# Sixteen expert tiles moved into the drain of the attention groups

## The diff under test

The first 16 expert tiles ("phase A") get a table, input buffers (`er_a`) and output buffers (`eo_a`) of their own; they are whole tiles of rows of the groups 0 to 11. Their table is computed by VectorE in three parts at step 17, and each engine executes its part of them at fixed places of the steps 18, 19 and 20. The 53 tiles that are left ("phase B") follow with a second table, computed behind the last instruction of phase A on VectorE. Phase A uses one bank for turned tiles (bank 6) and one for the second product (bank 7), phase B two each, as before. The rings of phase B have 8 output buffers and 8 store semaphores, where there were 4.

```diff
+NA = 16
+NB = NX - NA
+        FILL = {(NG + 2, 1): (0,), (NG + 2, 3): (1,), (NG + 3, 1): (2, 3), (NG + 3, 3): (4, 5), (NG + 4, 3): tuple(range(6, NA))}
+        def filled(body, u, t):
+            if isinstance(u, int):
+                for i in FILL.get((u, t), ()):
+                    body(i, Step(i, i))
...
@@ block.sync
-            sp.wait_ge(s_tab, 1)
+            sp.wait_ge(s_tab, ROWS_A)
+            for k in range(4):
+                sp.wait_ge(c_scat[k], 16 * T * 3)
+            for i in range(NA):
+                r = sp.value_load(ti[0:1, 0, i:i + 1], min_val=0, max_val=E * REGION - P)
+                sp.dma_start(er_a[:, i, :], rows[bass.ds(r, P), :]).then_inc(p_in[i], 16)
+            sp.wait_ge(s_tab, TABLE_A + 1)
             for e in range(E):
...
                 sp.dma_start(rows[bass.ds(r, P), :], pad[:, :]).then_inc(s_pad, 16)
             sp.wait_ge(s_pad, 16 * (SPARE + E))
...
@@ block.scalar, block.tensor, block.vector: body2, at the end of each t
+                    filled(body3, u, t)
...
@@ block.tensor, body3
+                    if on.first(1):
+                        dst = bank[6]
+                        need(pe, e_xt, i - 1)
+                    else:
+                        dst = bank[on.k(1)]
+                        need(pe, e_xt, i - 2)
...
+                    if on.first(3):
+                        dst = bank[7]
+                        need(pe, e_o, i - 3)
+                    else:
+                        dst = bank[6 + on.k(3)]
+                        need(pe, e_o, i - 4)
...
@@ block.vector
+            def tables_a(steps):    # 7, 8 and 3 instructions, each waiting for the one before
...
+            def tables_b():         # 20 instructions, each waiting for the one before
...
             def body3(i, on):
                 if on(0):
+                    if on.first(0):
+                        r = er_a[:, i, :]
+                        dve.wait_ge(p_in[i], 16)
+                    else:
+                        r = er_b[:, on.k(0, 8), :]
+                        dve.wait_ge(e_in[on.k(0, 8)], on.turn(0))
                     need(dve, e_tr, i - 1)
...
                     need(dve, e_f1, i - 1)
...
                 if on(4):
                     need(dve, e_f2, i - 3)
...
@@ block.vector, body2
+                    if isinstance(u, int) and u == NG + 1 and t < 3:
+                        tables_a(t)
+                    filled(body3, u, t)
             groups(dve, body2, S5, 8, 4, start=1)
...
+            tables_b()
             tiles3(dve, body3, 4)
@@ block.gpsimd, behind the scatters of all groups
+            for i in range(NA):
+                store(i, Step(i, i))
             tiles3(pool, store, 0)
```

More of the change, by code:

```diff
@@ L52 @@
 CB = 3 * T * H
-C_END = C_TILE + NX * E
+C_END = C_TILE + NB * E
 def constants():
@@ L68, in constants @@
     c[:, C_HALF:C_HALF + 16] = -0.5
-    c[:, C_TILE:C_END] = np.repeat(np.arange(NX), E)
+    c[:, C_TILE:C_END] = np.repeat(np.arange(NB), E)
     i = np.zeros((P, NT + 1), np.int32)
@@ L103, in build @@
         sel_bf = sb("sel_bf", [P, P], BF16)
-        w_raw = sb("w_raw", [P, TOK, D])
-        w_sc = sb("w_sc", [P, TOK, D])
+        tok_area = sb("tok_area", [P, NA * ROWW])
+        w_raw = tok_area[:, 0:TOK * D].rearrange("p (j d) -> p j d", j=TOK)
+        w_sc = tok_area[:, TOK * D:2 * TOK * D].rearrange("p (j d) -> p j d", j=TOK)
+        xt = tok_area[:, 2 * TOK * D:2 * TOK * D + 2 * TOK * P].rearrange("p (k c) -> p k c", k=2)
+        er_a = tok_area[:, :].rearrange("p (i d) -> p i d", i=NA)
         cols = sb("cols", [P, 4 + H])
@@ L132, in build @@
         nm1 = sb("nm1", [P, 2, T * TOK])
-        xt = sb("xt", [P, 2, TOK * P])
         x_flat = xs[:, :, :, :].rearrange("p a j e -> p (a j e)")
@@ L140, in build @@
         nm2 = sb("nm2", [P, 2, T])
-        xn = sb("xn", [P, 2, T, D])
-        xnt = sb("xnt", [P, 2, T * P])
+        xn_area = sb("xn_area", [P, NA * D])
+        xn = xn_area[:, 0:2 * T * D].rearrange("p (k t d) -> p k t d", k=2, t=T)
+        xnt = xn_area[:, 2 * T * D:2 * T * D + 2 * T * P].rearrange("p (k c) -> p k c", k=2)
+        eo_a = xn_area[:, :].rearrange("p (i d) -> p i d", i=NA)
         qt = sb("qt", [P, 2, T * P])
@@ L167, in build @@
         pos = sb("pos", [P, 4, T], I32)
[L169 to L173, removed]
+        te = sb("te", [1, 13, E + 5])
+        tei = sb("tei", [1, 3, E], I32)
+        tga = sb("tga", [1, 2, NA, E])
+        tg = x_flat[0:1, 0:2 * NB * E].rearrange("p (a i e) -> p a i e", a=2, e=E)
+        tn = sb("tn", [1, 4, NB])
         ti = sb("ti", [1, 2, NX], I32)
         pad = sb("pad", [P, ROWW])
-        er = sb("er", [P, 8, ROWW])
+        er_b = sb("er_b", [P, 8, ROWW])
         ex = sb("ex", [P, 2, D])
@@ L180, in build @@
         hidt = x_flat[:, 3072:3072 + 2 * HID].rearrange("p (k c t) -> p k c t", k=2, c=HC)
-        eo = sb("eo", [P, 4, D])
+        eo_b = sb("eo_b", [P, 8, D])
         s_cst = sem("s_cst"); s_wtok = sem("s_wtok"); s_watt = sem("s_watt"); s_wexp = sem("s_wexp")
@@ L205, in build @@
         s_tab = sem("s_tab"); s_pad = sem("s_pad"); s_padr = sem("s_padr")
+        p_in = [sem(f"p_in{i}") for i in range(NA)]
+        p_out = sem("p_out")
         e_in = [sem(f"e_in{i}") for i in range(8)]
@@ L208, in build @@
         e_ht = sem("e_ht"); e_f2 = sem("e_f2"); e_o = sem("e_o")
-        e_out = [sem(f"e_out{i}") for i in range(4)]
+        e_out = [sem(f"e_out{i}") for i in range(8)]
         x_t = x.rearrange("a (s j) e -> (a s) (j e)", j=TOK)
@@ L234, in build @@
         V_SET = 3
-        TABLES = 20
+        ROWS_A = 15
+        TABLE_A = 18
+        TABLES = TABLE_A + 20
         SET_UP = 12
@@ L253, in groups @@
                 body(u, u % ways, runs_at(u))
-        def stored(i, k):
-            return 16 * (i // 4 + 1) if isinstance(i, int) else (i - k) * 4 + 16
+        FILL = {(NG + 2, 1): (0,), (NG + 2, 3): (1,), (NG + 3, 1): (2, 3), (NG + 3, 3): (4, 5), (NG + 4, 3): tuple(range(6, NA))}
         class Step:
@@ L265, in __call__, with first, turn @@
                 return not isinstance(self.i, int) or 0 <= self.i - s < NX
+            def first(self, s):
+                return isinstance(self.i, int) and self.i - s < NA
             def k(self, s, ways=2):
                 return (self.c - s) % ways
+            def turn(self, s):
+                if isinstance(self.i, int):
+                    return 16 * ((self.i - s - NA) // 8 + 1)
+                return (self.i - (NA + 16 + self.c)) * 2 + 16 * ((16 + self.c - s) // 8 + 1)
+        def filled(body, u, t):
+            if isinstance(u, int):
+                for i in FILL.get((u, t), ()):
+                    body(i, Step(i, i))
         def tiles3(eng, body, lag):
-            for i in range(8):
+            for i in range(NA, NA + 16):
                 body(i, Step(i, i))
-            turns = (NX - 8) // 8
+            turns = (NB - 16) // 8
             with eng.Fori(0, turns) as turn:
                 for c in range(8):
-                    body(turn * 8 + (8 + c), Step(turn, c))
-            for i in range(8 + 8 * turns, NX + lag):
-                body(i, Step(i, i % 8))
+                    body(turn * 8 + (NA + 16 + c), Step(turn * 8 + (NA + 16 + c), c))
+            for i in range(NA + 16 + 8 * turns, NX + lag):
+                body(i, Step(i, i))
         @block.sync
@@ L307, in _ @@
                 sp.dma_start(rows[E * REGION + i * P:E * REGION + (i + 1) * P, :], pad[:, :]).then_inc(s_pad, 16)
-            sp.wait_ge(s_tab, 1)
+            sp.wait_ge(s_tab, ROWS_A)
[5 more added lines that the diff above has]
+            sp.wait_ge(s_tab, TABLE_A + 1)
             for e in range(E):
-                r = sp.value_load(tei[0:1, 0, e:e + 1], min_val=0, max_val=E * REGION - P)
+                r = sp.value_load(tei[0:1, 1, e:e + 1], min_val=0, max_val=E * REGION - P)
                 sp.dma_start(rows[bass.ds(r, P), :], pad[:, :]).then_inc(s_pad, 16)
@@ L320, in load_rows @@
                 r = sp.value_load(ti[0:1, 0, bass.ds(i, 1)], min_val=0, max_val=E * REGION + SPARE * P - P)
-                if not (isinstance(i, int) and i < 8):
+                if not (isinstance(i, int) and i < NA + 8):
                     sp.wait_ge(e_o, i - 7)
-                    sp.wait_ge(e_out[on.k(0, 4)], stored(i - 8, on.k(0, 4)))
-                sp.dma_start(er[:, on.k(0, 8), :], rows[bass.ds(r, P), :]).then_inc(e_in[on.k(0, 8)], 16)
+                    sp.wait_ge(e_out[on.k(0, 8)], on.turn(8))
+                sp.dma_start(er_b[:, on.k(0, 8), :], rows[bass.ds(r, P), :]).then_inc(e_in[on.k(0, 8)], 16)
             tiles3(sp, load_rows, 0)
@@ L481, in store @@
                 after(e_o, i + 1)
-                token = er[:, on.k(0, 8), TOKEN:TOKEN + 1].bitcast(I32)
+                if on.first(0):
+                    r, o, done = er_a[:, i, :], eo_a[:, i, :], p_out
+                else:
+                    r, o, done = er_b[:, on.k(0, 8), :], eo_b[:, on.k(0, 8), :], e_out[on.k(0, 8)]
```

(150 more changed lines are left out.)

## The computation

```python
h = _L0_tok_ref(x, ln_gamma, ln_beta, W, b)                 # LayerNorm, matmul, exact gelu
h = h + _L0_attn_ref(_layernorm(h), Wq, Wk, Wv, Wb, mixing, Wd, bd)
h = h + _L0_ffn_ref(_layernorm(h), w_gating, gamma, w1, w2)

# _L0_ffn_ref, with dispatch and combine built from the best expert of each token:
probs = softmax(x @ w_gating); idx1 = argmax(probs); gate1 = top1 / (top1 + top2 + EPS)
expert_in = einsum('bnd,bnec->ebcd', x, dispatch)           # a token goes to one of 6 experts
hidden = gelu(einsum('ebcd,edh->ebch', layernorm(expert_in, gamma), w1))     # 128 -> 512
expert_out = einsum('ebch,ehd->ebcd', hidden, w2)                            # 512 -> 128
out = einsum('ebcd,bnec->bnd', expert_out, combine)         # times gate1, back to token order
```

## The kernel as it stood

| what | value |
|---|---|
| median of 3 runs (lowest to highest) | 584.95 us (584.01 to 585.4) |
| the profiled execution's own time | 584.49 us |
| its span in the profile | 582.4 us |
| busy share of the span: PE, PEld, DVE, ACT, POOL | 84%, 64%, 69%, 59%, 62% |
| chain that ended last, by engine | PE 51%, DVE 15%, POOL 12%, issue 11%, ACT 6%, DMA 3% |

### Profiler output for the unedited kernel

The page is one execution under the profiler, slowest core; times in us unless marked ns, Lnnn a source line. Parts: engine busy times, 40 slices in busy tenths (PEclk is TensorE's granted clock), DMA queues, the critical chain, the costliest instruction groups (busy, mean ns, idle before and its releaser), DMA issues.

```text
span 582.4 us, 15720 instructions
## 1 busy us (share of the span) xinstructions
PE 491.1 (84%) x4183; PEld 374.8 (64%) x4184; DVE 401.3 (69%) x1397; ACT 345.0 (59%) x773; POOL 359.2 (62%) x606
## 2 busy tenths in 40 slices
PE   2789999968999999899878899986139999999992
PEld 1689999843555545555535555545039999999992
DVE  6778889526777889888878888797724555554550
ACT  1779999967766677676666666653014444444440
POOL 5667888733335677777767777777723454544553
PEclk9999999988999999999999999998559999999997
DMA  9446667300000000000000000001121222222220
GB/s 329 146 133 178 170 178 238 110 1 2 1 2 2 6 16 20 21 20 12 18 13 19 19 14 14 20 16 35 51 66 47 62 67 67 67 62 69 67 58 16
DMA packets 30323, 35.66 MB, mean 61 GB/s; under 512 B 5040, under 2 KB 18994, under 8 KB 30274
## 3 DMA queue, kind: packets, MB, share of 16 engines
q1 hardware_dynamic: 25344, 26.28, 15.8%
q0 software_dynamic: 4256, 8.53, 4.5%
q10 hardware_dynamic: 674, 0.27, 0.2%
HBM read 25.73 MB, written 9.66 MB: 61 GB/s over the span
## 4 chain that ended last, share of the span: by engine, by line
PE 51%; DVE 15%; POOL 12%; issue 11%; ACT 6%; DMA 3%; DVEq 1%; SPq 0%; POOLq 0%; ACTq 0%
PE bank L854 10%; PE bank L861 9%; PE bank L736 5%; PE bank L664 5%; POOL rs L368 4%; POOL rows L388 3%; DVE xs L1030 3%; PE bank L807 3%; PE bank L677 3%; PE bank L794 3%; PE bank L753 2%; PE bank L764 2%; DVE mx L1059 2%; PE bank L808 2%; PE bank L718 2%
## 5 line engine op out<-in xcount | busy, mean ns | idle before, releaser
L483 POOL DMA_INDIRECT out<-eo,er x69 | 68.0, 985 | 79.6 <-DVE eo L1179 76.6
L388 POOL DMA_INDIRECT rows<-row,pos x64 | 67.2, 1051 | 24.1 <-issue 23.2
L1172 DVE TENSOR_SCALAR xs<-w_sb,cols 128x512 f32 x69 | 34.2, 495 | 61.0 <-PE bank L854 59.6
L854 PE MATMUL bank<-ext,xs 128*128 128x128 f32 x552 | 75.7, 281 | 0.0
L861 PE MATMUL bank<-w_sb,xs 128*128 x552 | 73.9, 278 | 0.0
L736 PE MATMUL bank<-xs,qt 128*64 128x512 f32 x256 | 69.9, 624 | 3.7 <-DVE xs L1030 3.3
L1059 DVE TENSOR_REDUCE mx<-bank 128x8 f32<-128x512 f32 x64 | 43.9, 686 | 38.1 <-PE bank L739 35.2
L854 PEld LDWEIGHTS bank<-ext,xs 128*128 128x128 f32 x552 | 68.9, 196 | 1.3 <-issue 1.3
L664 PE MATMUL bank<-w_sc,xt 128*128 128x128 f32 x512 | 69.6, 279 | 0.0
L861 PEld LDWEIGHTS bank<-w_sb,xs 128*128 128x128 f32 x552 | 68.0, 194 | 0.1
L633 ACT ACTIVATE xs<-bank 128x512 f32<-128x512 f32 x69 | 41.2, 597 | 45.2 <-PE bank L854 44.2
(11 more groups left out here) (163 smaller groups left out, 1011.1 us busy)
## 6 DMA issues: line engine op xcount, KB each, us to landing
xs<-in_x SPq DMA_DIRECT2D x64, 256.0 KB, 2.8
er<-rows SPq DMA_DIRECT2D x69, 66.0 KB, 1.8
w_sb<-in_w SPq DMA_DIRECT2D x12, 256.0 KB, 4.9
out<-eo,er POOLq DMA_INDIRECT x69
rows<-row,pos POOLq DMA_INDIRECT x64, 2.4
rows<-pad SPq DMA_DIRECT2D x12, 66.0 KB, 3.1
cst<-in_cf SPq DMA_DIRECT2D x1, 493.0 KB, 4.9
w_att_sb<-in_w_att SPq DMA_DIRECT2D x1, 330.0 KB, 7.2
```

What stands on the lines that cost most here:

```text
L388: nc.gpsimd.indirect_dma_start(out=rows[:, :], out_offset=bass.IndirectOffsetOnAxis(ap=pos[:, k, t:t + 1], axis=0), in_=row[:, k, t, 0:ROW ...
L483: nc.gpsimd.indirect_dma_start(out=out, out_offset=bass.IndirectOffsetOnAxis(ap=token, axis=0), in_=eo[:, on.k(0, 4), :], in_offset=None, ...
L854: ins = mm(bank[2 + on.k(2)][:, c * P:(c + 1) * P], w1c[:, on.k(2), c * P:(c + 1) * P], ext[:, on.k(2), :], start=True, stop=True, skip_gr ...
```

## Forecast, written ahead of the run

A serial chain, then TensorE at 1.90 us a tile, was taken to bound the end; 39 us later phase B start + 3 left-over products - 30 for 16 tiles moved = 12, plus 2 at half clock: 599 us, range 588 to 613.

## On the chip

Run time went up by 3.9%.

The changed kernel took 608.27 us (median of 4 runs, 604.24 to 609.66), the kernel before 584.66 us on the same chip: a ratio of 1.0392, 95% interval 1.034 to 1.0444. The profiled execution took 608.87 us with a span of 607.0 us. It is slower by 23.6 us.

A forecast was written before the change was run, and what follows sets the result against it.

The forecast's parts named there:

- the ten tiles: Phase A tiles behind the last routing: one bank for second products stops overlap, about 3.0 us each, 30 us, to about 460.
- the left-over products: Second products of tiles 13 to 15, still to do on TensorE after its standstill before phase B: 3 us.
- tiles at half clock: Extra time for tiles that TensorE runs at the lower granted clock: 2 us added to the forecast.
- The drain: Steps up to the last routing: table A 3.6 us, VectorE waiting in tiles 2 to 5 9 us; ends about 430.
- The second serial chain: Table B starts only after phase A, then padding 7 us and a load 2 us; phase B's first tile about 470.
- The half clock: Case that TensorE's granted clock stays at half through phase A: total over 610 us.
- The other side: Drain waits overlap its latencies, phase A keeps 1.90 us a tile: 9 + 11 us back, about 578 us; faster 0.08.

## Review

### Why the prediction was right, and where its sizes were off

I forecast 599 us (588 to 613) against 584.95 before, slower, and it took 608.27. The direction, the range and the mechanism of the loss held. Each of the four steps below came out longer than forecast, and the two that missed by most, the ten tiles and the left-over products, have the same cause.

**The main cause is the single bank for phase A's second product.** With that product alternating between two banks from the fifth tile on, and nothing else changed, the kernel took 588.35 us, so the one bank accounts for 19.9 of the 23.6 us. VectorE's part of the ten tiles behind the last routing then fell from 35.9 to 21.9 us, and the stretch from phase B's first tile to the end from 127.5 to 121.1. The product of a tile may not overwrite the bank until VectorE has combined the tile before; VectorE does that behind the scaling of `w1`, which waits for the first product of the same turn. So both engines take turns: 3.58 us a tile instead of 1.90. This is the mechanism that was forecast.

Where the 24.6 us between the two spans (582.4 and 607.0) lie, by the two timelines:

| step | before | after | difference | forecast |
|---|---|---|---|---|
| last routing ends | 417.3 | 432.7 | +15.4 | +13 |
| ten tiles behind it, on VectorE | none | 35.9 | +35.9 | +30 |
| from there to the first tile of the long loop | 13.5 | 10.9 | -2.6 | -3.5 |
| from that tile to the end | 151.6 | 127.5 | -24.1 | -27 |

The forecast's 2 us for tiles at half clock stand beside these four and have no row of their own; no run shows them by themselves.

- **The drain** was forecast to end at 430, by 3.6 us for table A (the table of phase A's tiles, on VectorE) and 9 us in which VectorE waits for TensorE's products inside the tiles; it ended at 432.7. With all 16 tiles put behind the last routing, that routing ended at 423.7: so the six tiles in the drain cost it 9.0 us, and the rest is 6.4 us. That the 9 came out is partly luck: VectorE is busy with these six tiles for 5.6 us by the trace, which the forecast left out, and only one of its waits for their products is long, 3.93 us. Table A's three stretches are 2.2, 1.9 and 0.5 us long, 4.6 in all, and 1.3 us of the distance was there ahead of them, from what is open. The six tiles are no loss there: without them in the drain the kernel took 610.01 us, not less than 608.27.
- **The ten tiles** of phase A that stand behind the last routing were mis-sized, 3.0 us each where 3.58 was measured. I took the period of the overlapped products, 1.90 us, and added a wait of 0.9 (which makes 2.8, rounded up to 3.0). The wait measured 1.14. And products that don't overlap keep TensorE busy for longer: 16.85 us for seven tiles, 2.41 each, where seven overlapped tiles took 13.30, 1.90 each.
- **The left-over products** of tiles 13 to 15 were mis-sized too: 3 us forecast, 30.4 - 24.1 = 6.3 measured (30.4 is 16 tiles of 1.90). They still use the one bank at the start of phase B. With two banks the stretch from phase B's first tile to the end is 151.6 - 121.1 = 30.5 us shorter than before, and nothing is left over, although that kernel too began phase B at a low granted clock, 0.52 from 465 to 470 us. The longer rings of phase B, which the change also brought, gave nothing that these numbers show.
- **The second serial chain** (table B, the table of phase B's tiles, then padding, then the first load) was forecast at 10 us and took 10.9. With table B put ahead of the ten tiles the kernel took 603.62 us, 4.7 less, which is not clear of the scatter; with two banks in both, the same move took it from 588.35 to 582.7 us, 5.7 less, which is. This is why the idle time that the change was to fill came back. I had read the 13.5 us of before as padding and a load. In the trace of before the load waited for the last scatters, which landed at 427.9 us, and not for the padding; behind phase A the scatters are done, and the padding, which lands at 476.8 us, takes their place.
- **The half clock** did not hold through phase A, which I had priced at over 610: from 440 to 470 us its serial tiles ran at 1.00, and 0.50 to 0.76 was seen in most five-microsecond windows of the drain up to 440 us and of the restart.
- **The other side**, 578 us (the forecast's own terms give 599 - 20 = 579) if phase A kept 1.90 us a tile and the waits vanished in the drain, did not happen as built. With the second bank and the earlier table together it took 582.7 us: only 2.4 us ahead of the 585.08 of before. By its timeline the last routing then ends 17.1 us late (434.4) and table B takes 5.6 us behind it, in which TensorE waits again (7.12 us). That uses up nearly all there was to win: the 13.5 us of idle time and the six tiles done in the drain, 6 x 1.90 = 11.4 us.

The Trainium skill, in "TensorE: Matmul & The Clock Gate", section "HAM oscillation — how this bites in real kernels", says of one matmul kernel that adding PSUM double-buffering gave no further gain. Here a second bank gave 19.9 us, and for this kernel the measurement decides: VectorE must empty the bank between two products, and stands behind a wait for TensorE when it does (1.14 us a tile).

### What to carry to other kernels

A piece of a pipelined loop that is moved elsewhere can lose its speed with its double buffers, as here (3.58 us a tile for 1.90): count, for the moved piece, which product waits for which reader, and follow the wait through the reader's own order of instructions. And when work is moved ahead to fill an idle stretch, see what made the stretch idle, and follow the wait that ended last (here the scatters before, the padding after): if such a chain still starts only behind the moved work, the stretch is moved and not filled.

### What the runs showed of the hardware

TensorE's granted clock fell some microseconds earlier than before. In the kernel before it was 1.00 from 380 to 400 us, and 0.94 and then 0.50 in the two windows of five microseconds from 400 on; in the first of them TensorE waited 2.51 us for VectorE, up to 404.45. After, table A's instructions stand on VectorE between the score products, and the score product at 397.6 us took 2.02 us where the one before it had taken 1.06, and the windows from 395 and from 400 us stood at 0.75 and at 0.50, the lower of the two levels (1.2 of 2.4 GHz). In the serial tiles from 440 to 470 us, with a wait of 1.14 us in most of them, it stayed at 1.00. What tells these two apart was not tried.

Moving gelu into the drain, where exp is still needed, also made ScalarE switch its table five times from the drain on, where it was once, at 1.28 us each. The Trainium skill, in "ScalarE: Activation LUTs", section "What ACT_TABLE_LOAD costs", gives about 1283 ns for the load, and the trace agrees (1283 ns); it puts a whole switch at 2.66 us, but here 1.31 us passed from the end of a copy (422.33) to the start of the gelu behind the load (423.64), and the measurement decides. VectorE waited 0.34 us for the exp behind one of the loads; what the switches cost in all was not measured by itself.
